# The setup of a fused cross-attention and expert kernel, written as one opening per engine

## The diff under test

The one load semaphore becomes one for each load or pair of loads, and the loads are issued from two queues: context, rows, `wo`, `wq` and most others from SyncE, and `wk`, the gate, `rms_w` and `bk` from ScalarE. Step -1 is taken out of `run_steps`. In its place each engine has a written-out order in which its parts of step -1 stand among the setup operations. The key projection's second half goes to another PSUM bank. The fixed patterns move from VectorE to GpSimd, the clearing of `out_bank` from VectorE to ScalarE, and the ones of `v_aug` are written only in the column that isn't overwritten. The two small products that had the same left operand (`bv_rep`) become one with 264 columns. The loop over the later steps has the same body. In cut form ("..." stands for what is left out):

```diff
...
-    for s in range(-1, first):
+    for s in range(first):
...
-            for dst, src in ((wk_in, wk), (wv_in, wv), (wq_in, wq), (wo_sb[:, :, 0:D], wo)):
-                sp.dma_start(dst, src.rearrange("(t p) n -> p t n", p=P)).then_inc(weights_loaded, 16)
+            sp.dma_start(wo_sb[:, :, 0:D], wo.rearrange("(t p) n -> p t n", p=P)).then_inc(wo_loaded, 16)
+            sp.dma_start(wq_in, wq.rearrange("(t p) n -> p t n", p=P)).then_inc(wq_loaded, 16)
+            sp.dma_start(bq_sb, bq.rearrange("(j p) -> p j", p=P),
+                         allow_slow_non_contiguous=True).then_inc(wq_loaded, 16)
+            sp.dma_start(mask_bias, mask.rearrange("a b t s -> (a b t) s")).then_inc(mask_bias_loaded, 16)
             sp.dma_start(bv_cols, bv.rearrange("(t p) -> p t", p=P),
-                         allow_slow_non_contiguous=True).then_inc(weights_loaded, 16)
+                         allow_slow_non_contiguous=True).then_inc(out_biases_loaded, 16)
             sp.dma_start(bo_cols, bo.rearrange("(t p) -> p t", p=P),
-                         allow_slow_non_contiguous=True).then_inc(weights_loaded, 16)
-            sp.dma_start(mask_bias, mask.rearrange("a b t s -> (a b t) s")).then_inc(weights_loaded, 16)
-            sp.dma_start(bvo, bo.partition_broadcast(T)).then_inc(weights_loaded, 16)
-            sp.dma_start(rms_cols, rms_w.rearrange("(t p) -> p t", p=P),
-                         allow_slow_non_contiguous=True).then_inc(weights_loaded, 16)
-            sp.dma_start(gw_rows, gate_w).then_inc(weights_loaded, 16)
-            sp.dma_start(b1_rows, b1.rearrange("e (f p) -> (e f) p", p=P)).then_inc(weights_loaded, 16)
+                         allow_slow_non_contiguous=True).then_inc(out_biases_loaded, 16)
+            load_batch(1, 1)
+            sp.dma_start(wv_in, wv.rearrange("(t p) n -> p t n", p=P)).then_inc(wv_loaded, 16)
+            sp.dma_start(b1_rows, b1.rearrange("e (f p) -> (e f) p", p=P)).then_inc(b1_loaded, 16)
             sp.wait_ge(mask_cleared, 1)
             for g in range(QUADS):
                 sp.dma_start(mask_rows[g * 32 + QUAD:(g + 1) * 32, 0:S],
                              mask.rearrange("a b t s -> (a b t) s")[g * QROWS:(g + 1) * QROWS]).then_inc(mask_loaded, 16)
-            load_batch(1, 1)
+            sp.dma_start(bvo, bo.partition_broadcast(T)).then_inc(bvo_loaded, 16)
...
+            sp.wait_ge(const_dve, N_MEMSETS)
+            step(Step(-1))
+
+            sp.wait_ge(wk_split, 2)
+            sp.wait_ge(wq_scaled, 1)
+            sp.wait_ge(wv_split, 2)
+            sp.wait_ge(mask_ready, R_MASK_KEYS)
+            sp.wait_ge(pair_keep_ready, 2)
+            sp.wait_ge(wo_gate_copied, 1)
+            sp.wait_ge(gate_bias_copied, 1)
+            sp.wait_ge(b1_copied, 1)
             run_steps(sp, step, PEELED_FIRST, DIRECT)
...
-            pool.wait_ge(setup_copied, N_SETUP_COPIED)
+            def fixed_columns():
+                for g in range(QUADS):
+                    first = slice(32 * g, 32 * g + QUAD)
+                    pool.tensor_copy(head_rows[first], ident[first, 32 * g:32 * g + QUAD]).then_inc(patterns_ready, 1)
+                    pool.wait_ge(patterns_ready, 2 * g + 1)
+                    pool.tensor_copy(maxima[:, 32 * g + QUAD:32 * (g + 1)], ident[0:T, QROWS * g:QROWS * (g + 1)]
+                                     ).then_inc(patterns_ready, 1)
+                    pool.wait_ge(patterns_ready, 2 * g + 2)
+
+            def fixed_rows():
+
+                pool.wait_ge(mask_ready, R_MASK_KEYS)
+                pool.wait_ge(q_parts_ready, 2)
+                pool.wait_ge(ctx_low_ready, 2 * len(CTX_SPANS))
+                for g in range(QUADS):
+                    first = slice(32 * g, 32 * g + QUAD)
+                    pool.memset(mask_keys[first, g].rearrange("p c k -> p (c k)"), 1.0).then_inc(patterns_ready, 1)
+                pool.wait_ge(patterns_ready, 3 * QUADS)
+
+            opening = Step(-1)
+            fixed_columns()
             for i in range(len(CTX_SPANS)):
                 context_low(0, 0, i)
             queries_rstd(0, 0)
+            queries_rstd(1, 1)
+            context_low(1, 1, 0)
+            pool.wait_ge(pair_keep_ready, 2)
+            mask_queries(opening)
+            context_low(1, 1, 1)
+            fixed_rows()
+            pool.wait_ge(w1_scale_ready, 1)
+            pool.wait_ge(bvo_ready, 1)
             run_steps(pool, step, PEELED_FIRST, DIRECT)
...
-            for dst, src in ((bk_sb, bk), (bq_sb, bq)):
-                act.dma_start(dst, src.rearrange("(j p) -> p j", p=P),
-                              allow_slow_non_contiguous=True).then_inc(weights_loaded, 16)
-            act.wait_ge(setup_pe, 1)
...
+            act.dma_start(wk_in, wk.rearrange("(t p) n -> p t n", p=P)).then_inc(wk_loaded, 16)
+            act.dma_start(gw_rows, gate_w).then_inc(gate_loaded, 16)
+            act.dma_start(rms_cols, rms_w.rearrange("(t p) -> p t", p=P),
+                          allow_slow_non_contiguous=True).then_inc(rms_loaded, 16)
+            act.dma_start(bk_sb, bk.rearrange("(j p) -> p j", p=P),
+                          allow_slow_non_contiguous=True).then_inc(wk_loaded, 16)
+            act.wait_ge(constants, N_CONST_POOL)
+
+            nc.scalar.activation(out_bank.rearrange("p (a b) -> p a b", b=P),
+                                 ident[:, :].unsqueeze(1).to_broadcast([P, BANK // P, P]), ACT.Copy, scale=0.0
+                                 ).then_inc(out_cleared, 1)
...
+            copy_gate()
+            copy_woT()
             normalize_queries(0, 0)
+            act.wait_ge(bk_scaled, 1)
+            keys_high(0, 0, 0)
             copy_queries_in(0)
+            copy_wo_gate()
+            copy_b1()
+            context_high(1, 1, 0, 0)
+            act.wait_ge(bq_scaled, 1)
+            queries_high(0)
+            copy_gate_bias()
+            keys_high(0, 0, 1, scoreT_bank[0])
+            normalize_queries(1, 1)
+            context_high(1, 1, 0, 1)
+            copy_queries_in(1)
             run_steps(act, step)
...
             pe.wait_ge(constants, N_CONST_POOL)
-            pe.wait_ge(weights_loaded, 16 * N_WEIGHTS)
-            for j in range(DT):
-                mm = pe.transpose(tail_bank[:, j * EXPERTS:(j + 1) * EXPERTS], gw_rows[:, j * P:(j + 1) * P],
-                                  ident[0:EXPERTS, 0:EXPERTS])
-            mm = pe.transpose(tail_bank[:, DT * EXPERTS:DT * EXPERTS + EXPERTS * FT], b1_rows,
-                              ident[0:EXPERTS * FT, 0:EXPERTS * FT])
-            mm.then_inc(setup_pe, 1)
...
+            def spread_keep():
+                pe.wait_ge(mask_ready, R_KEEP)
+                pe.wait_ge(keep_ready, 1)
+                pe.matmul(tail_bank[:, 0:T], keep_ones, keep_diagonal, start=True, stop=True).then_inc(pair_rows_kept, 1)
+
+            def transpose_b1():
+                pe.wait_ge(b1_loaded, 16)
+                pe.transpose(scoreT_bank[1][:, 0:EXPERTS * FT], b1_rows, ident[0:EXPERTS * FT, 0:EXPERTS * FT]
+                             ).then_inc(b1T_ready, 1)
+
+            def out_bias():
+                pe.wait_ge(biases_spread, 2)
+                pe.wait_ge(wo_gate_copied, 1)
                 for j in range(DT):
-                    mm = pe.matmul(scoreT_bank[2][:, t * EXPERTS:(t + 1) * EXPERTS], woT[:, j, t * P:(t + 1) * P],
-                                   gate_centre[:, j], start=j == 0, stop=j == DT - 1)
-            mm.then_inc(wo_gate_ready, 1)
-
-            pe.wait_ge(const_dve, N_CONST_DVE)
-            for j in range(DT):
-                mm = pe.matmul(proj_bank[0][0:T, 0:D], bv_rep[:, j, :], wo_sb[:, j, 0:D], start=j == 0, stop=j == DT - 1)
-            mm.then_inc(setup_pe, 1)
-            pe.matmul(proj_bank[1][:, 0:T], keep_ones, keep_diagonal, start=True, stop=True).then_inc(setup_pe, 1)
-            pe.wait_ge(wo_gate_copied, 1)
-            for j in range(DT):
-                pe.matmul(scoreT_bank[1][0:T, 0:EXPERTS], bv_rep[:, j, :], wo_sb[:, j, D:], start=j == 0, stop=False)
-            for j in range(DT):
-                mm = pe.matmul(scoreT_bank[1][0:T, 0:EXPERTS], bo_rep[:, j, :], gate_centre[:, j], start=False,
-                               stop=j == DT - 1)
-            mm.then_inc(gate_bias_ready, 1)
-            pe.wait_ge(setup_copied, N_SETUP_COPIED)
+                    pe.matmul(shared_bank[3][0:T, 0:WO_COLS], bv_rep[:, j, :], wo_sb[:, j, :], start=j == 0, stop=False)
+                for j in range(DT):
+                    mm = pe.matmul(shared_bank[3][0:T, D:WO_COLS], bo_rep[:, j, :], gate_centre[:, j], start=False,
+                                   stop=j == DT - 1)
+                mm.then_inc(out_bias_ready, 1)
...
-                    pe.wait_ge(k_low_ready, DT * (b + 1))
+                    pe.wait_ge(k_low_ready, DT * (b + 1) if st.in_loop or b > 0 else 1)
...
+            opening = Step(-1)
+            transpose_gate()
+            transpose_wo()
+            average_gate()
```

(211 more changed lines are left out.)

70 lines of the change are left out of this document (14 added, 56 removed).

## The program it belongs to

```python
def _L0_xattn_ref(v, k, q, mask, wq_w, wq_b, wk_w, wk_b, wv_w, wv_b, wo_w, wo_b):
    qh = _split_heads(q @ wq_w + wq_b, b, sq)
    kh = _split_heads(k @ wk_w + wk_b, b, sk)
    vh = _split_heads(v @ wv_w + wv_b, b, sk)
    logits = jnp.einsum('bhqd,bhkd->bhqk', qh, kh) / jnp.sqrt(jnp.float32(DEPTH))
    logits = logits + mask * NEG_BIG
    attn = jax.nn.softmax(logits, axis=-1)
    out = jnp.einsum('bhqk,bhkd->bhqd', attn, vh)
    return out.transpose(0, 2, 1, 3).reshape(b, sq, D_MODEL) @ wo_w + wo_b

def _L0_ffn_ref(x, rms_w, gate_w, W1, b1, W2, b2):
    xn = x * jax.lax.rsqrt(jnp.mean(x * x, axis=-1, keepdims=True) + EPS) * rms_w
    scores = jax.nn.softmax(jnp.einsum('btd,ed->bte', xn, gate_w), axis=-1)
    top1_idx, top1_score = jnp.argmax(scores, axis=-1), jnp.max(scores, axis=-1)
    for e in range(E):
        h = jax.nn.silu(jnp.einsum('btd,df->btf', xn, W1[e]) + b1[e])
        out = jnp.where((top1_idx == e)[..., None], jnp.einsum('btf,fd->btd', h, W2[e]) + b2[e], out)
    return out * top1_score[..., None]

x = x + _L0_xattn_ref(ctx_1024, ctx_1024, _layernorm(x), mask, ...)
x = x + _L0_ffn_ref(_layernorm(x), ...)
```

## Where the time went without the edit

| | before |
|---|---|
| median of 3 runs | 863.55 us |
| the profiled execution, its own time | 864.86 us |
| span of the profiled execution | 863.1 us |
| PE (TensorE matmul) busy | 779.3 us, 90% |
| VectorE (DVE) busy | 575.4 us, 67% |
| GpSimd (POOL) busy | 521.8 us, 60% |
| ScalarE (ACT) busy | 436.4 us, 51% |
| PE's share of the chain that ended last | 89% |

### One profiled run, no edit

How to read it: one execution, slowest core, us unless ns; L and a number is a source line. 1 busy time by engine, 2 the same in 40 slices (tenths; PEclk the granted TensorE clock), 3 DMA queues, 4 the chain that set the end, 5 groups by cost and what they waited for, 6 DMA issues and landing times.

```text
span 863.1 us, 28101 instructions
## 1 busy us (share of the span) xinstructions
PE 779.3 (90%) x8532; PEld 557.7 (65%) x8532; DVE 575.4 (67%) x1870; ACT 436.4 (51%) x1039; POOL 521.8 (60%) x727
## 2 busy tenths in 40 slices
PE   2579999999999999999999999998149999999994
PEld 1346666666666666666666666665038888888773
DVE  5166777777777777777777777774737666665442
ACT  1226666666666666666666666655005333332331
POOL 0367677767776677677766777765143655556311
PEclk9979999999999999999999999999559999999997
DMA  4276667766786678768876887671531222223210
GB/s 118 66 199 172 187 173 195 204 183 171 196 207 176 172 196 214 204 185 209 223 194 186 211 217 198 177 190 40 197 116 50 76 82 85 84 83 99 53 31 7
DMA packets 103383, 130.08 MB, mean 151 GB/s; under 512 B 12989, under 2 KB 89943, under 8 KB 102808
## 3 DMA queue, kind: packets, MB, share of 16 engines
q1 hardware_dynamic: 97176, 116.38, 50.1%
q0 software_dynamic: 5600, 12.87, 5.0%
q10 hardware_dynamic: 544, 0.00, 0.0%
HBM read 94.07 MB, written 36.06 MB: 151 GB/s over the span
## 4 chain that ended last, share of the span: by engine, by line
PE 89%; DVE 4%; issue 2%; DMA 1%; ACT 1%; SPq 1%; POOL 0%; POOLq 0%; DVEq 0%; ACTq 0%
PE ps L1297 12%; PE ps L1317 11%; PE ps L1105 10%; PE ps L1076 10%; PE ps L1070 9%; PE ps L1121 9%; PE ps L1135 8%; PE ps L1053 5%; PE ps L1156 4%; PE ps L1184 4%; PE ps L1170 2%; PE ps L1159 1%; PE ps L1282 1%; PE ps L1061 1%; PE ps L1177 1%
## 5 line engine op out<-in xcount | busy, mean ns | idle before, releaser
L813 ACT ACTIVATE arena_b<-ps 128x448 f32<-128x448 f32 (+1 forms) x384 | 194.0, 540 | 120.0 <-PE ps L1070 87.3
L1459 DVE CUSTOM_DVE_ANT_0 arena_w<-ps,arena_w 112x375 bf16<-112x375 f32 x256 | 140.1, 547 | 78.2 <-PE ps L1053 75.2
L1459 DVE CUSTOM_DVE_ANT_0 arena_b<-ps,arena_w 112x375 bf16<-112x375 f32 x256 | 139.6, 545 | 0.0
L1076 PE MATMUL ps<-arena_b,arena_w 128*128 128x448 bf16 x384 | 131.6, 357 | 0.4 <-DVE arena_b L1468 0.4
L1070 PE MATMUL ps<-arena_b 128*128 128x224 f16 x768 | 131.9, 260 | 0.0
L954 ACT ACTIVATE arena_b<-ps,b_sb 128x256 f32<-128x256 f32 (+1 forms) x176 | 64.2, 429 | 127.5 <-PE ps L1297 127.4
L1297 PE MATMUL ps<-arena_b,w_parts 128*128 128x256 f16 (+1 forms) x1056 | 111.8, 255 | 2.1 <-DVE arena_b L1637 1.6
L638 POOL TENSOR_TENSOR arena_b<-arena_b 128x512 f16<-128x512 f32 x64 | 55.9, 874 | 80.7 <-ACT arena_b L822 80.7
L1297 PEld LDWEIGHTS ps<-arena_b,w_parts 128*128 x1056 | 91.0, 98 | 19.5 <-issue 5.0
L1070 PEld LDWEIGHTS ps<-arena_b 128*128 128x128 f16 x768 | 72.6, 98 | 42.5 <-issue 6.5
L632 POOL TENSOR_TENSOR arena_w<-arena_w 128x448 f16<-128x448 f16 x64 | 65.7, 1047 | 56.7 <-ACT arena_w L838 56.7
(11 more groups left out here) (205 smaller groups left out, 1299.8 us busy)
## 6 DMA issues: line engine op xcount, KB each, us to landing
arena_b<-k_spill SPq DMA_DIRECT2D x128, 192.0 KB, 3.9
arena_b<-in_L_ffn_W SPq DMA_DIRECT2D x64, 256.0 KB, 4.7
arena_b<-q_spill SPq DMA_DIRECT2D x128, 112.0 KB, 4.3
k_spill<-arena_b SPq DMA_DIRECT2D x32, 384.0 KB, 2.5
arena_b<-in_ctx SPq DMA_DIRECT2D x32, 375.0 KB, 5.0
arena_w<-in_x SPq DMA_DIRECT2D x64, 112.0 KB, 4.8
q_spill<-arena_w SPq DMA_DIRECT2D x32, 224.0 KB, 2.1
rows<-arena_w SPq DMA_DIRECT2D x32, 224.0 KB, 2.3
```

The costliest lines, as they stand in the source:

```text
L813: nc.scalar.activation(probsT[u % PROB_BUFFERS][0:n], scoreT_bank[c][0:n, 0:QUAD * T], ACT.Exp, scale=1.0 / SCALE_SCORES).then_inc(probs_r ...
L1076: return pe.matmul(scoreT_bank[c][:, 0:QUAD * T], mask_keys[:, quad, c, :], max_rows[par].rearrange("p h t -> p (h t)"), start=start, stop ...
L1459: nc.vector.tensor_tensor_reduce(out=masked_scores[r % 2], in0=shared_bank[r][0:T, 0:S], in1=mask_bias, scale=-1.0, scalar=3.4e38, op0=ALU ...
```

## Forecast, written ahead of the run

A chain of waits between engines bounds the opening, TensorE the loop. Step 0 moves from 42.4 to 26.5 us, about 16 us saved and passed on whole: 847.5 us predicted, range 843 to 853.

## On the chip

Change in run time: -1.6%.

The changed kernel takes 849.0 us (median of four runs, 848.36 to 850.03) where the kernel before takes 862.92 us; the ratio is 0.9836 with a 95% interval of 0.9821 to 0.9851, 13.9 us less. A second series gave 848.77 against 863.02 us, a ratio of 0.9826 (0.9812 to 0.9839). The prediction was 847.5 us, in a range of 843 to 853.

The account below looks back on a forecast made before the run.

Parts of the forecast that it names:

- What bounds the opening: Ahead of step 0: a chain of waits between engines; last setup load lands 5.19 us after issue at 7.27; step 0 at 42.44.
- TensorE's work packed: Ahead of step 0: TensorE's 16.1 us of work, some 1.5 before about 8.5 us, the rest back to back until about 23.
- The start: In the opening: context and wk, first in two queues, land at about 5 to 6 us; key projection begins at about 8.5.
- The tail: Between last key product and step 0: high and low parts, four mask scalings (1.08 us), row fills; step 0 at 26 to 27.
- Passing through: From step 0 on: TensorE, busy 294 of 300 us, bounds an unchanged loop, so about 16 us saved should reach the end whole.
- the way to a slower kernel: In the loop: shifted loads make TensorE wait about 0.6 us more in some 30 steps, 18 us, about 866 us; slower: chance 0.03.

## Review

### Why the prediction was right

The main cause of the 14 us is that the opening ahead of the first scores of batch 0 became 15.2 us shorter, and that nearly all of it reaches the end. It became shorter because no engine waits for the last of all loads and setup products fill the gaps of the first projections (10.9 us together), and because TensorE no longer waits for fixed patterns written by VectorE (4.4 us). Step 0 started at 42.44 us before and at 27.20 after; the first transposed scores moved from 61.1 to 46.2, the last of them from 601.0 to 586.2 and the first expert product from 643.1 to 628.3 us, 14.8 to 14.9 each. The time fell by 13.9 us, with 12.9 to 15.4 as the interval, and in a second series by 14.3 us.

Point by point:

- **What bounds the opening.** The prediction called it a chain from engine to engine behind a wait for the last of all loads. With the separate semaphores kept but every compute engine made to wait for all loads, step 0 started at 32.94 us and the kernel took 855.1 us, 6.1 more than the changed kernel: the largest single part of the gain. (In the new order of loads the last one landed at 13.6 us and not at 12.5 as before, so some 1.2 of these belong to the order of loads.)
- **TensorE's work packed.** The prediction put TensorE's work back to back from about 8.5 us and through by 23, 14.6 us of the 16.1. Its key products began at 9.20, it idled for 0.76 us before 12.02, worked from there without a wait and was through at 22.05. It had 12.1 us of work in between and not 14.6: 2.3 us of it stood ahead of the first key product and not 1.5, 0.6 came behind the last one, and the whole was 15.0 us and not 16.1. The prediction did not price this part by itself. With all setup ahead of step -1, step 0 started at about 31 us and the kernel took 852.6 us where the changed one beside it took 848.8: placing is worth 3.8 us.
- **The start.** The first key product began at 9.20 us against 8.5 forecast. It hung on the split of `wk`, ready at 9.14, and not on the context: the 1 KB load of `bk`, last in ScalarE's queue and counted with `wk`, landed only at 7.97 us.
- **The tail, the term that was mis-sized.** The prediction had 3.5 us from the last key product to step 0 (23 to 26.5); it was 5.1 (22.07 to 27.20). GpSimd's fills took 1.80 us and not 1.1, VectorE's mask scalings 1.58 and not 1.08, and half a microsecond lay between the last fill and the first scores. That TensorE was through a microsecond earlier cancelled most of it, so the start of 26.5 us missed by only 0.7; that the two misses had opposite signs is luck. VectorE had idled for 1.9 us right ahead of the low part and GpSimd for 2.4 us while the masks were not yet scaled; whether the scalings and fills can go there no run shows.
- **A part the prediction left unnamed.** Moving the fixed patterns from VectorE to GpSimd, alone in the kernel before, brought step 0 to 38.01 us and the time from 863.7 to 859.8. TensorE had waited 4.1 us for them before its bias products, because they counted on the same semaphore. Behind the move it is GpSimd's writing of them, until 22.00 us, that step -1 waited for.
- **Passing through.** The prediction argued that TensorE, busy for 98% of the loop, hands saved time on, and that the loop would not lengthen. The window from the first to the last transposed scores is 539.90 us before and 540.00 after; the way to a slower kernel, 0.6 us more per step, did not come about.

So the 15.2 us divide into 4.4 for the patterns and 10.9 for waits and order. Undone singly, the waits for separate loads cost 5.7 us at the start of step 0, and the placing of the setup among the parts of step -1 cost 4.0; undone together, 10.9 (38.07 less 27.20). With the order undone already, the waits are worth 6.9 (38.07 less 31.19), and with the waits undone, the order 5.1 (38.07 less 32.94). The smaller parts (a second bank for keys, a joined product, earlier context) were not tried singly; with both undone they made up for the 1.6 us by which the loads were complete later than in the kernel before with the patterns moved.

### What to carry to other kernels

Where the body is bound by one engine, price the opening by a single number, the time at which that engine's first steady work starts; it reached the end nearly one for one here. First split the semaphore that everything counts on (loads, and constants that nobody needs yet), since with that, and the setup still whole ahead of the first step, step 0 started at 31.19 us and not at 42.44, 11 of the 15 us; interleaving the setup with the first step's work gave another 4. And when a comparison by two series differs from the shift in the trace by a microsecond or two, run both kernels again on one chip before looking for a cause.

### What the runs showed that was not expected

**TensorE's clock rises at a time that the program alone doesn't set.** The kernel with all setup ahead of step -1 took 1.13 us for six 375-column products in one execution and 2.06 us in the next, on another chip, at the same place within 0.3 us. One chip gives such a spread by itself as well: of eight runs of the kernel with waits and order undone, five took 856.45 to 858.01 us at a mean granted clock of 0.966 to 0.968, and three took 859.78 to 861.87 at 0.957 to 0.963. What part the chip has stays open. The changed kernel had its expert stage at full clock sooner than the kernel before; the windows of the kernel before, in the first microseconds of its expert products (the third number from the end is the granted clock):

```profile
647.00:649.00 2.00, 2.00 (x11) 1.40 (x10) 0.82 (x2) 1.59 (x4) 1.70 (x2) 0.50 0.34 88
649.00:651.00 2.00, 2.00 (x20) 1.72 (x19) 1.58 (x4) 1.11 (x3) 0.44 (x1) 0.96 0.25 86
```

and those of the changed kernel:

```profile
630.20:632.20 2.00, 2.00 (x16) 1.78 (x15) 0.00 (x0) 1.03 (x1) 1.38 (x3) 0.80 0.39 113
632.20:634.20 2.00, 2.00 (x21) 1.76 (x20) 0.84 (x2) 1.99 (x6) 1.70 (x2) 1.00 0.32 74
```

The granted clock was 0.50, the lower of the two levels (1.2 GHz of 2.4), until about 6 us after the first expert product before (643.1) and 3 us after it in the other (628.3), though TensorE was busy throughout. Three microseconds less at half the clock are about 1.6 us (an estimate from these rows), nearly the 1.7 us by which this stage was shorter (220.00 and 218.30 us), so that is no merit of the change as far as the rows show. The Trainium skill, "TensorE: Matmul & The Clock Gate", section "What's actually happening", calls the rise run-variable, because what decides it runs freely and does not restart with a kernel; the two executions of one kernel agree.

**The clock column can miss it.** Six key products of 375 columns in step 0 of the changed kernel:

```profile
28.73:30.79 2.06, 2.06 (x7) 1.01 (x8) 1.91 (x8) 0.00 (x0) 1.12 (x2) 1.00 1.06 210
```

and the same products in the kernel with all setup ahead of step -1:

```profile
32.49:34.55 2.06, 2.06 (x7) 1.03 (x8) 1.88 (x8) 0.00 (x0) 1.98 (x3) 0.50 0.83 255
```

The column shows 1.00 and 0.50 over the same 2.06 us. In the opening it shows 1.00 too, over 2.06 us for such a group at 9.20 us in the changed kernel. In the kernel with all setup ahead, such a group took 1.13 us where the column showed 1.00, and 2.06 where it showed 0.50; here 2.06 us stands at 1.00. So the durations of equal products are the better measure of the level.

**VectorE and GpSimd took longer side by side.** The four mask scalings took 1.58 us in the changed kernel. Its timeline of VectorE:

```profile
23.21 1.58 DVE L1546 TENSOR_SCALAR arena_w<-arena_b 128x384 bf16<-128x384 f32 x4
```

and of GpSimd in the same stretch:

```profile
23.50 0.80 POOL L674 TENSOR_TENSOR arena_b<-arena_b 128x238 f16<-128x238 f32 x1 [2.45 <-ACT arena_b L904]
```

With all setup first, GpSimd is idle while VectorE scales:

```profile
13.89 1.16 DVE L1544 TENSOR_SCALAR arena_w<-arena_b 128x384 bf16<-128x384 f32 x4
...
31.58 0.63 POOL L674 TENSOR_TENSOR arena_b<-arena_b 128x238 f16<-128x238 f32 x1
```

The scalings take 0.42 us less apart and the subtraction 0.17 less. In the kernel before with the patterns moved alone, GpSimd's first 4x4 copy met the scalings, and it was GpSimd that was slow:

```profile
17.09 1.24 POOL L732 CAST arena_w<-ident 4x4 bf16<-4x4 f32 x1 [15.53 <-DVE arena_b L1404]
...
18.66 0.18 POOL L732 CAST arena_w<-ident 4x4 bf16<-4x4 f32 x1
```

The four scalings took their 1.16 us there, and the copy 1.24 us where the next one took 0.18. The Trainium skill, "SBUF — State Buffer", section "Terms", has the two engines arbitrate for one pair of SBUF ports, one holding it while the other waits; these longer times fit that, and no run here tells this cause from another. An engine that fills a gap is not free when it works beside the engine on the path.
